# Taking the keys' running maximum one tile later in the projection loop of a graph layer

**Profile.** One profiled execution on the slowest core, in us unless ns is written; L12 is line 12 of the kernel. 1 busy time (PEld: TensorE's weight loads), 2 busy tenths in 40 slices (PEclk: granted clock), 3 DMA queues, 4 the chain that ended last, 5 costly groups with the idle time before them and its releaser, 6 DMA issues. The chain is left out here.

```text
span 1914.2 us, 26047 instructions
## 1 busy us (share of the span) xinstructions
PE 1586.4 (83%) x8843; PEld 1288.0 (67%) x8843; DVE 1340.8 (70%) x3104; ACT 941.7 (49%) x2482; POOL 1156.4 (60%) x874
## 2 busy tenths in 40 slices
PE   2897765999977699997766899997666999569999
PEld 1344445999844589995435799964455999459998
DVE  6776786677689776775887577778873666576813
ACT  0114523666654266574442566654334767238543
POOL 0326675778888677787676577888754777240100
PEclk9898987999999799998888899998888999789999
DMA  6566464556675545657555455685596555320002
GB/s 136 146 182 171 123 159 117 147 152 168 165 197 145 155 129 156 160 158 177 152 135 147 131 158 137 173 198 156 147 196 159 141 160 157 102 49 1 1 1 68
DMA packets 209507, 263.78 MB, mean 138 GB/s; under 512 B 119557, under 2 KB 158313, under 8 KB 209376
## 3 DMA queue, kind: packets, MB, share of 16 engines
q0 software_dynamic: 148128, 164.73, 34.5%
q1 hardware_dynamic: 61248, 97.40, 18.5%
HBM read 190.42 MB, written 70.70 MB: 136 GB/s over the span
## 5 line engine op out<-in xcount | busy, mean ns | idle before, releaser
L497 POOL DMA_INDIRECT QWB<-q_tab,dst_i x400 | 534.9, 1337 | 204.3 <-issue 109.7
L504 POOL DMA_INDIRECT KV<-kv_tab,src_i x400 | 538.7, 1347 | 192.2 <-issue 116.7
L1294 PE MATMUL bank<-hT,w_big 128*128 128x125 f32 x4000 | 471.5, 277 | 0.0
L1294 PEld LDWEIGHTS bank<-hT,w_big 128*128 128x128 f32 x4000 | 461.6, 194 | 0.3
L1303 PE MATMUL bank<-w_down,hg 128*125 128x256 f32 x2000 | 453.3, 380 | 0.0
L1303 PEld LDWEIGHTS bank<-w_down,hg 128*125 128x125 f32 x2000 | 366.7, 188 | 50.5
L1095 ACT ACTIVATE hg<-bank,b_mix 128x125 f32<-128x125 f32 x800 | 226.7, 373 | 70.2 <-PE bank L1294 69.7
L1341 PE MATMUL bank<-w_qkv,hT 128*125 128x512 f32 x400 | 206.9, 643 | 0.0
L1336 PE MATMUL bank<-w_qkv,hT 128*125 128x256 f32 x400 | 116.2, 416 | 74.1 <-DVE qe L797 47.6
L1084 ACT ACTIVATE hT<-bank,ln 128x125 f32<-128x125 f32 x200 | 90.2, 451 | 157.5 <-PE bank L1278 154.9
L758 DVE SCALAR_TENSOR_TENSOR S<-S,same 125x264 f32<-125x264 f32 x320 | 158.8, 496 | 11.3
(11 more groups left out here) (226 smaller groups left out, 2130.7 us busy)
## 6 DMA issues: line engine op xcount, KB each, us to landing
log<-S SPq DMA_DIRECT2D x80, 595.0 KB
QWB<-q_tab,dst_i POOLq DMA_INDIRECT x400, 4.3
KV<-kv_tab,src_i POOLq DMA_INDIRECT x400, 5.8
log<-S SPq DMA_DIRECT2D x80, 69.1 KB
w_big<-in_L_mix_W SPq DMA_DIRECT2D x4, 1024.0 KB, 10.9
w_down<-in_L_mix_W SPq DMA_DIRECT2D x4, 1024.0 KB, 18.3
kv_tab<-kvs SPq DMA_DIRECT2D x5, 577.5 KB
xm<-in_x SPq DMA_DIRECT2D x5, 560.0 KB
```

What stands on the lines that cost most here:

```text
L497: gp.indirect_dma_start(out=Q[:, b % 2, t, :], out_offset=None, in_=q_tab, in_offset=bass.IndirectOffsetOnAxis(ap=dst_i[:, b * T + t:b * T ...
L504: gp.indirect_dma_start(out=KV[:, b % 2, t, :], out_offset=None, in_=kv_tab, in_offset=bass.IndirectOffsetOnAxis(ap=src_i[:, b * T + t:b * ...
L1294: ins = mm(psH(i, half)[:, k, :], w_big[:, c, (4 * half + k) * 128:(4 * half + k + 1) * 128], columns_in[:, c, :], start=(c == 0), stop=(c ...
```

**Starting point.**

- median of 3 runs: 1910.03 us (1908.87 to 1914.17)
- profiled execution, its own time: 1915.95 us
- its span: 1914.2 us
- PE busy: 1586.4 us (83%)
- DVE busy: 1340.8 us (70%)
- ACT busy: 941.7 us (49%)
- POOL busy: 1156.4 us (60%)
- projections of the second layer: about 538 to 624 us of the span

**Reference program.**

```python
q = jax.nn.softmax(split(x @ Wq) * scale, axis=-1)   # over the 32 features of a head
k = jax.nn.softmax(split(x @ Wk) * scale, axis=-2)   # over all 3125 nodes
v = split(x @ Wv)
context = jnp.einsum('bhnd,bhne->bhde', k, v)
out = jnp.einsum('bhnd,bhde->bhne', q, context)
```

**Change tried.** The running maximum of tile i is no longer taken in the turn of tile i. In the turn of tile i, behind the subtraction of its queries, VectorE takes the maximum of tile i-1. In the turn of tile 0 none is taken, and that of tile 24 is taken behind the loop, after the edge work of tile 24. The number and the size of the instructions stay as they were.

```diff
+                def largest_key(i, before):
+                    v.wait_ge(kv_read, L * NT + i + 1)
+                    need(before)
+                    return mark(nc.vector.tensor_tensor(kmx[:, :].rearrange("p (c f) -> p c f", c=C), kmx[:, :].rearrange("p (c f) -> p c f", c=C),
+                                                        keys_of[:, i, :, :], ALU.max))
...
                 for i in range(NT):
...
-                    def largest_key():
-                        v.wait_ge(kv_read, L * NT + i + 1)
-                        need(n_max)
-                        return mark(nc.vector.tensor_tensor(kmx[:, :].rearrange("p (c f) -> p c f", c=C), kmx[:, :].rearrange("p (c f) -> p c f", c=C),
-                                                            keys_of[:, i, :, :], ALU.max))
-
-                    n_max = largest_key()
+                    if i:
+                        n_max = largest_key(i - 1, n_max)
                     edges(EDGES["a", L, i])
                     if g and j == 1:
                         query_sums(L, g - 1)
+                n_max = largest_key(NT - 1, n_max)
                 need(n_max)
                 v.sem_inc(km_col, 1)
```

**Outcome.** New time over old: 0.990, so faster.

The changed kernel takes 1887.80 us, the median of 6 runs (1885.42 to 1892.40). The kernel before takes 1908.91 us in the runs beside it (6 runs, 1904.32 to 1914.17). The medians lie 21.1 us apart. The ratio of the runs is 0.990, with a 95% interval of 0.9876 to 0.9923, so the change makes the kernel about 1% faster. The forecast was 1895 us.

A forecast was written before the change was run, and what follows sets the result against it. The forecast took TensorE and VectorE, late by turns, to bound the projections. Some 22 us of waits before edge work or sums, less 7 us for gathers, leaves 15 us: 1910 - 15 = 1895 us, range 1880 to 1908 us.

The forecast's parts named there:

- TensorE and VectorE take turns at being late: In the projections: VectorE is late behind edge work, TensorE standing 47.6 us for its subtraction; elsewhere VectorE catches up and waits.
- the wait in front of the maximum would nearly vanish: In the projections: VectorE's 28 waits for ScalarE's key copies, 44.3 us, should nearly go, using keys copied a tile ago.
- waits in tiles without edge work only move: Projection tiles without edge work: VectorE will stand for the next queries instead, which came 0.27 us late anyway in one place.
- The first term that was mis-sized: In the projections: half of the waits before the maximum, some 22 us, stand before edge work or sums.
- The second term: Edge work that starts sooner meets some of VectorE's 46.6 us of waits for gathered keys and values; 7 us taken off.
- the saving lasts to the end: Feed-forward stages follow the projections with nothing taken from them, so what a projection stage saves should last to the end.
- The way to the other side: Gathers as late as edge work is early; last maximum, 0.43 us in four layers, and worse-timed edge work add: 1914 us.

**Why the prediction was right, and which terms of its sum were off.**

The main cause of the 21.1 us: VectorE no longer stands for ScalarE's copy of the keys just before it begins the edge work or the queries' sums of a tile. In the trace of before these waits came to 28.1 us in 18 places, out of 44.3 us in 28 places in front of the running maximum. With the maximum taken late in those tiles alone the kernel took 1888.57 us against 1904.86 us for the kernel before beside it, a ratio of 0.9903, as the change's own 0.990 (16.3 us by the medians). With it taken late in all the other tiles alone it took 1911.86 us, a ratio of 1.0032: the waits there were worth nothing.

- What bounds the projections: the forecast was that TensorE and VectorE take turns at being late. That was right, but not complete. TensorE's stand for the queries' subtraction fell from 47.6 to 32.5 us, and VectorE's busy time in the projections stayed. ScalarE takes a turn too: in front of the same products TensorE stood 26.4 us for ScalarE's copies of the transposed tiles before, and 28.6 us after. The clock is left out of the forecast as well: in the projections of the third layer TensorE was granted 0.88 before and 0.91 after. It was 0.88 to 0.89 there in the three kernels in which VectorE stands for the keys just before edge work, and 0.91 to 0.92 in the three in which it does not. How much of the saving came by this stays open.
- That the wait in front of the maximum would nearly vanish was right: 44.3 us before, no line of it after. The Trainium skill, Perfetto Trace Analysis, section Optimization Strategy, says to find the gaps on the engine of interest and what releases them. The trace agrees that this finds the place, but the size of the gap was not its price: 44.3 us of gap gave 21.1 us of time.
- That waits in tiles without edge work only move was right, and the run with the lag in those tiles alone shows it. In the trace after, the wait for the next queries grew from 6.4 to 26.3 us, by 19.9 us, where the waits in tiles without edge work or sums were 16.2 us. TensorE multiplies a tile's keys and values before the next tile's queries, so where VectorE is early it stands for one or the other.
- The first term that was mis-sized: the share of the waits in front of edge work or sums. It was estimated as half, some 22 us, from three examples. Counted one by one in the trace of before it is 28.1 us. With four of five gathers of keys and values left out the new order shortened the projections by 27.7 us, so together these waits were worth about their full length there. TensorE's busy time fell by 11.7 us between those two runs, so the match is no proof that the waits alone did it.
- The second term: 7 us taken back by the gathers. The direction was right: in the projections of the second and fourth layers the wait for gathered keys grew from 1.74 to 4.22 us and from 2.80 to 4.19 us, 3.9 us together. The size stays open between bounds. By medians the change is worth 21.1 us with the gathers and 23.1 us with most of them left out, which is 2 us for this term; the two come from different sets of runs, between which the kernel before itself moved by 4 us. By the lengths of the projections in single profiled executions it is 27.7 against 19.9 us, 7.8 us. Of that, 4.4 us lie in the two layers with the waits. In the other two VectorE stood for no gather; 2.7 us of their 3.4 us stand in the trace as longer waits for the next queries, and the cause of that was not tested.
- That the saving lasts to the end was right. The projections of the four layers are 19.9 us shorter in the profiled executions, and the medians 21.1 us.
- The way to the other side, that the gathers would eat the whole gain and the last maximum would add some 4 x 0.43 us, did not come. The read of the transposed maxima waited 1.8 us before and 3.3 us after, so the last maximum, now behind the last edge work, cost about 1.5 us in four layers by this wait.

The forecast of 1895 us was 7 us too high, for the first of these terms above all: 28.1 in the place of 22 us. With 28.1 us the forecast's own sum gives 21.1 us, just what was measured. That is partly luck, for of the 7 us that it takes off only 3.9 us are found as waits for gathers.

**What to carry to other kernels.**

On an engine that runs in the order of its program, sort the waits by what stands right behind them. Here the waits in front of long work were worth nearly their full length where nothing else held that work up (27.7 of 28.2 us). The waits in front of something that came late anyway were worth nothing, and turned up under another name. If a small instruction needs a slow neighbour's result and nobody needs its own result soon, take it one turn later, and put it behind the instruction that frees the neighbour. Then look at what feeds the long work, here the gathers, for it sets how much of the gain is kept.

**What was not expected of the hardware.**

ScalarE's copy of the keys was late in tiles 10, 15 and 20 for a reason that was not in the forecast. TensorE had long made the keys, but ScalarE first had to exponentiate 1280 columns (1.27 us) and to copy the next transposed tile (0.44 and 0.45 us). The exponential itself had stood for VectorE, 0.43, 1.00 and 2.70 us in front of these three tiles of the second layer. So VectorE had waited for work that it had released itself. The Trainium skill, Trainium Architecture — The Big Picture, section What this means for kernel authors, says that the engines are independent and one does not block another unless a semaphore stands between them. The trace agrees: with the semaphore's wait moved behind the next queries, ScalarE's order unchanged, VectorE began the edge work of tile 20 at 598.21 us, before ScalarE's copy at 598.67 us.

Leaving out four of five gathers of keys and values took the old order from 1904.86 to 1865.05 us, 39.8 us, where 5 to 20 us had been expected from 46.6 us of waits. VectorE's waits for gathers behind the last projections were only 12.0 us. The trace shows a longer wait of another kind. In the view of ScalarE's waits, before and with the gathers left out:

```profile
ACT L L1111 <- DMA log<-S: 21.8, 1, 21.8
```

```profile
ACT L L1111 <- DMA log<-S: 4.0, 1, 4.0
```

ScalarE stood for a store of edge results, and VectorE behind it for ScalarE's edge weights (20.27 us before). SyncE issues these stores in order, behind two loads of the skip rows. Before, and with the gathers left out:

```profile
1402.38 34.30 SPq L458 DMA_DIRECT2D kvs<-skip_d  x2
```

```profile
1380.50 19.14 SPq L458 DMA_DIRECT2D kvs<-skip_d  x2
```

So up to 17.8 of the 39.8 us can lie in a store that was late behind these loads. No run parts it from the rest. It does not bear on the change, for ScalarE's wait was 21.5 us after it, and 3.9 us after it without the gathers.
